# Other places for the gathered steps in the first hop of a three-layer graph convolution

### What is the reference?

```python
def tagconv(x, src, dst, norm, W, b):            # one layer, K = 3 hops
    out = x @ W[0]
    h = x
    for k in range(1, K + 1):
        msg = norm[:, None] * h[src]             # gather along the edges
        h = segment_sum(msg, dst, num_segments=N)  # add up by target node
        out = out + h @ W[k]
    return out + b

h = relu(tagconv(x, ..., W1, b1))
h = relu(tagconv(h, ..., W2, b2))
y = layernorm(x + tagconv(h, ..., W3, b3))
```

### What does the change do?

In the first hop the gathered steps stand at other dense targets. Dense target i is the i-th of the 20 (index 19 is the short tile 24). The five gathered tiles were complete after dense targets 5, 9, 13, 17 and 19; now after 4, 7, 10, 13 and 16. The number of steps, fetches, slots and matmuls is the same, and the other eight hops keep their order.

```diff
-FIRST = {3: 2, 5: 5, 7: 7, 9: 10, 11: 12, 13: 15, 15: 17, 17: 20, 18: 22, 19: 25}
+FIRST = {3: 3, 4: 5, 6: 8, 7: 10, 9: 13, 10: 15, 12: 18, 13: 20, 15: 23, 16: 25}
```

### What did one profiled run look like?

How to read it: one execution, slowest core, us unless ns; L and a number is a source line. 1 busy time by engine, 2 the same in 40 slices (tenths; PEclk the granted TensorE clock), 3 DMA queues, 4 the chain that set the end, 5 groups by cost and what they waited for, 6 DMA issues and landing times.

```text
span 1791.6 us, 19785 instructions
## 1 busy us (share of the span) xinstructions
PE 1416.0 (79%) x7584; PEld 651.7 (36%) x7584; DVE 638.4 (36%) x1628; ACT 358.5 (20%) x863; POOL 811.4 (45%) x902
## 2 busy tenths in 40 slices
PE   4987887878777797869786977779778977896677
PEld 3544443333333342324232433334223422342223
DVE  6955432323233353214221423335222322243334
ACT  4744431101011120101110111112001100111112
POOL 6454445463533325553555343542553454444442
PEclk9999998888888898879888988889888988898879
DMA  4332223332222223332333222222332332233332
GB/s 126 111 89 71 68 77 99 91 103 66 78 71 68 68 61 95 92 90 70 98 100 93 65 73 68 85 74 63 93 88 74 90 90 86 71 97 99 103 88 66
DMA packets 86714, 150.43 MB, mean 84 GB/s; under 512 B 18845, under 2 KB 60501, under 8 KB 86614
## 3 DMA queue, kind: packets, MB, share of 16 engines
q0 software_dynamic: 39184, 107.00, 21.1%
q1 hardware_dynamic: 47430, 42.10, 7.3%
HBM read 116.91 MB, written 32.11 MB: 83 GB/s over the span
## 4 chain that ended last, share of the span: by engine, by line
PE 68%; issue 16%; another core or an unknown queue 8%; DVE 4%; ACT 2%; POOL 2%; DMA 0%; POOLq 0%; DVEq 0%
PE pb L1110 51%; PE pb L1022 7%; PE pb L1024 4%; PE pb L1041 3%; PE pb L945 2%; PE pb L1115 1%; PE pb L1088 1%; DVE pb L1454 1%; ACT A L832 1%; DVE V L1425 1%; DVE gT L1403 1%; ACT t L911 1%; POOL GB L791 1%; PE pb L1060 1%
## 5 line engine op out<-in xcount | busy, mean ns | idle before, releaser
L1110 PE MATMUL pb<-V,A 128*128 128x512 f16 x4104 | 1068.7, 404 | 224.2 <-issue 219.1
L791 POOL DMA_INDIRECT GB<-vh,KS x810 | 776.6, 959 | 928.8 <-PE pb L1041 535.8
L1110 PEld LDWEIGHTS pb<-V,A 128*128 128x128 fp8e4 x4104 | 409.8, 102 | 783.4 <-issue 409.5
L1454 DVE SCALAR_TENSOR_TENSOR pb<-pb,cst,t 128x256 f32<-128x256 f32 (+1 forms) x225 | 110.2, 490 | 673.7 <-ACT t L911 518.4
L911 ACT ACTIVATE t<-pb,cst 128x256 f32<-128x256 f32 (+1 forms) x250 | 118.1, 472 | 862.0 <-remote 584.9
L1022 PE MATMUL pb<-Whl,gT 128*128 128x512 f16 x576 | 218.8, 403 | 39.2 <-issue 22.7
L1024 PE MATMUL pb<-Whl,gT 128*128 128x256 f16 x576 | 164.5, 286 | 34.9 <-issue 34.7
L1425 DVE SCALAR_TENSOR_TENSOR V<-V,pb 128x256 f16<-128x256 f16 (+1 forms) x225 | 94.1, 420 | 96.1 <-ACT V L885 79.5
L885 ACT ACTIVATE V<-pb 128x256 f16<-128x256 f32 (+1 forms) x225 | 85.6, 382 | 130.4 <-DVE pb L1454 119.8
L1022 PEld LDWEIGHTS pb<-Whl,gT 128*128 128x128 f16 x576 | 58.3, 101 | 131.1 <-issue 79.8
L1459 DVE SCALAR_TENSOR_TENSOR w<-bb,cst,t 128x256 f32<-128x256 f32 (+1 forms) x50 | 24.2, 483 | 193.0 <-ACT t L911 151.7
(11 more groups left out here) (193 smaller groups left out, 607.3 us busy)
## 6 DMA issues: line engine op xcount, KB each, us to landing
vh<-V SPq DMA_DIRECT2D x216, 128.0 KB
GB<-vh,KS POOLq DMA_INDIRECT x810
xr<-in_x SPq DMA_DIRECT2D x24, 128.0 KB
out<-g SPq DMA_DIRECT2D x24, 128.0 KB
xr<-in_W SPq DMA_DIRECT2D x16, 128.0 KB
V<-in_x SPq DMA_DIRECT2D x4, 384.0 KB, 6.5
V<-in_x SPq DMA_DIRECT2D x3, 512.0 KB, 5.3
V<-in_W SPq DMA_DIRECT2D x2, 512.0 KB, 4.5
```

Source lines behind the costliest of these rows:

```text
L791: pool.indirect_dma_start(GB[:, slot, :], None, vh[vbuf[(L, k + 1)]][:, :], bass.IndirectOffsetOnAxis(ap=KS[:, p:p + 1], axis=0))\
L1110: mm = pe.matmul(acc[:, :], A8[:, a, t * P:(t + 1) * P], src[:, a, :], start=False, stop=(n == NT - 1), skip_group_check=True)
L1454: dve.scalar_tensor_tensor(hi, hi, cst[0:r, 1, t:t + 1], lt, ALU.mult, ALU.add).then_inc(S["s_d1"], 1)
```

### What were the times without the change?

| What | Value |
|---|---|
| time, median of 3 runs | 1788.74 us (1787.25 to 1788.84) |
| time of the profiled execution | 1793.48 us |
| span of the profiled execution | 1791.6 us |
| TensorE busy | 1416.0 us, 79% |
| GpSimd busy | 811.4 us, 45% |
| VectorE busy | 638.4 us, 36% |
| ScalarE busy | 358.5 us, 20% |
| granted TensorE clock, mean | 0.874 |
| chain that ended last | PE 68%, issue 16%, another core or an unknown queue 8% |

### What was expected?

The prediction took the first hop's end to be bound by the last gathered tile, behind its chain of indirect fetches. Gains of 1.8 + 2, about 3.8 us off, gave 1785.0 us, range 1778 to 1792.

### Faster or slower?

The edit cost 1.5% of the run time.

| What | Before | After |
|---|---|---|
| time, median | 1786.72 us (8 runs) | 1812.47 us (7 runs) |
| ratio, 95% interval | | 1.0153 (1.0132 to 1.0173) |
| profiled execution's own time, span | 1793.48, 1791.6 us | 1810.71, 1808.9 us |
| last dense target before the short tile ends | 254.96 us | 288.93 us |
| next hop's first pass ends (its L1115) | 273.22 us | 298.15 us |

The change made the kernel 1.5% slower, 25.75 us by the medians. In the traces the loss arises in the first hop: the last matmul of the fourth dense target (index 3) starts at 101.57 us before and at 101.59 us after, and from there to the end of the next hop's first pass one takes 171.65 us and the other 196.56 us, 24.9 us more. The rest of the span took 1518.4 us before and 1510.7 us after.

A forecast was written before the change was run, and what follows sets the result against it.

The forecast's parts named there:

- The hop's end is bound by the last gathered tile, and closing earlier takes 1.8 us off: End of first hop: the twelve windows behind the short tile leave the path that sets the end, about 1.8 us off.
- The work moves to targets where TensorE is held by the building of the count matrix, so most of it vanishes there: Earlier dense targets of the first hop: the moved gathered matmuls mostly vanish while TensorE is held; no separate size given.
- The unnamed stalls shrink at the end, and most of that returns earlier, 2 us net: ScalarE's L911 waits (20.2 us, one of 9.0) shrink near the hop's end, mostly return at earlier targets; 2 us net credited.
- None should arrive late: First hop's indirect fetches: each still has sixteen slots ahead of it, so none should arrive late.
- The way to end slower that was named: First hop's fetches in runs of eighteen: unnamed stalls grow by half of 20.2 us, adding 10.1, about 1795 us; slower: 0.20.

### Why was the prediction wrong?

The main cause: the change joined short runs of GpSimd's indirect fetches (the row gathers of the first hop) into four long ones, and a long unbroken run holds TensorE up far more than its parts do. Beside a run, a dense target (one pass of 25 matmuls over all source tiles) takes longer than without fetches by about the whole time of each fetch past the fifth. Here is what it takes over the same target with the hop's later 74 fetches left out, by the run beside it:

| Fetches in the run | Extra us of the target | Mean |
|---|---|---|
| 8 (kernel before) | 2.5, 4.3, 4.3, 4.1 | 3.8 |
| 10 (kernel before) | 4.7, 7.9, 4.9 | 5.8 |
| 16 (new order, the last two fetches of each group held back until the next dense target is done: four targets; old order, fetches held back until a tile's last step: three) | 14.8, 14.0, 13.6, 15.0, 13.5, 13.5, 15.4 | 14.3 |
| 18 (changed kernel) | 15.5, 16.8, 16.7, 16.6 | 16.4 |
| 12 and 6, 2.2 to 2.9 us apart (new order with half the bytes: one; with half the rows: four) | 8.7, 9.8, 9.6, 8.5, 9.7 | 9.3 |

From 8 to 18 that is 12.6 us for ten fetches, 1.26 us each, and a fetch takes 1.25 us of GpSimd. By that line a group of eighteen broken into twelve and six would cost 7 + 1 fetches, 10.0 us, an estimate from the rows of unbroken runs; 8.5 to 9.8 us were measured. From the end of dense target 3 to the end of the next hop's first pass the fetches cost the changed kernel 65.6 us, all in those four targets, and the kernel before 41.1 us: 32.8 us in seven targets, 7.3 us in the close of the hop and 1.0 us in two others. The difference is 24.5 us. With the 0.4 us by which the new order is longer without fetches that gives 24.9 us, the difference of the two traces in this stretch; the medians differ by 25.75 us.

- "The hop's end is bound by the last gathered tile, and closing earlier takes 1.8 us off": right as a size. With the later fetches left out of both orders, the close (from the last dense target ahead of the short tile to the end of the next hop's first pass) took 11.0 us in the old order and 9.2 us in the new.
- "The work moves to targets where TensorE is held by the building of the count matrix, so most of it vanishes there": wrong. With those fetches left out TensorE was busy 24.00 of 24.00 us in the same targets, at full clock. It isn't the building that holds it but the fetches; without them the new order was 0.4 us longer over the hop, 131.0 against 130.5 us, so the moved matmuls cost elsewhere what they saved at the end.
- "The unnamed stalls shrink at the end, and most of that returns earlier, 2 us net": this is the step that failed, in sign and size. The close did gain (18.3 to 9.2 us, fetches included), but four targets grew to 23.5 to 24.9 us. The forecast took the stall as a cost per fetch, which moves with it. It is a cost per fetch beyond the first few of a run, so joining two runs costs five fetches, about 6 us, each time, and four pairs were joined: 24.5 us more of stalls where 2 us less were forecast.
- "None should arrive late": right; no gathered step of the changed kernel waited for a fetch.
- The way to end slower that was named, runs of eighteen in place of eight and ten, is what happened. Its price of 10.1 us was half of ScalarE's waits for an unnamed releaser at L911 alone; from 100 to 268 us that line didn't grow (20.2 to 17.6 us), and L832, which was left out, went from 21.9 to 47.9 us. With 24.5 us for all stalls and 0.4 us for the moved matmuls the sum would have been about 25 us slower. The range, up to 1792 us, didn't hold this rival's own 1795.

That run length makes the loss, and not the order, is shown from both sides. The new order without the later fetches costs 0.4 us. The old order with its fetches held back, so that runs of sixteen and two stand in place of eight and ten, took 15.6 us more, with three targets at 20.8 to 22.8 us. Runs of eight and ten in the new order were not tried; where its eighteen fetches broke into twelve and six, with half the bytes or half the rows, the targets took 16.7 to 17.9 us.

### What carries over to other kernels?

Where an engine queue issues indirect fetches, look in its timeline for the runs between two waits, and price a run by what the other engines do while it lasts, not by its fetches one by one. Work that is moved earlier also moves what it frees: here two groups of steps at neighbouring targets freed eighteen slots at once. Before a changed fetch is read as the cause of a shorter time, see whether its runs are still unbroken: fetching half the rows took 7 us off each of these targets, but the runs had broken up too. A wait put down to no one, on several engines at once, is best traced to the signal that ended it.

### What did the runs show of the hardware?

TensorE's signals fell up to 14.2 us behind the recorded ends of its matmuls while GpSimd's indirect fetches ran, and came within 0.02 us of them for the first four groups beside the run. The Trainium skill, page "SBUF — State Buffer", section "SBUF: two separate sides", says that engine ports and DMA ports are disjoint and that DMAs and compute don't slow each other. Here TensorE was 100% busy without the fetches and a target went from 8.0 to 23.5 us with them; the measurement decides, though it doesn't show that SBUF is where they meet.

Halving the bytes of each fetch changed nothing where the run of eighteen stayed unbroken (25.6, 25.0, 24.5 us). A pause of 2.2 to 2.9 us after twelve fetches went with an extra time of 8.5 to 9.8 us in place of 16.4 us, with 128 rows as with 64. Whether the rows, GpSimd's work for them or something else holds TensorE back stays open, and so does why the runs broke in all four groups with half the rows. So does what sets the five: the first sixteen fetches of this hop, and the run of twenty-four that opens the next one in the new order without later fetches, left TensorE free for longer (there two targets of 5.9 us, then one of 23.9 us).
